# Graph attention with layer norm on one core: other order of the first loads, eight load buffers, masks turned two pairs at a time

## What was changed

The entity matrix is loaded once more, whole and in its natural order (`ent_nat`), as the second load; q is worked out from it, and four small matmuls with the identity put q into the blocks' order (`q_order`). The copy in the blocks' order (`ent_sb`) is loaded by SyncE after x and after the sixth chunk has landed; the first weighted sum waits for it. The x loads no longer wait for the entities. There are eight load buffers. `made_by` gives even numbers, so that pairs are turned, stored and counted two at a time in every fourth step. TensorE asks for q after four pairs and for the highest p after pair 11; VectorE takes three of the eight rows of p from ScalarE, and the entities' sums move from ahead of the first step into steps 8 and 12.

```diff
--- before.py
+++ after.py
@@ -18,7 +18,7 @@
 CHUNK = 4
 CHUNKS = STEPS // CHUNK
 LATE = NB // CHUNK - 1
-RAWS = 5
+RAWS = 8
 RING = 44
 SLOTS = 5
 XS = 4
@@ -56,6 +56,9 @@
 FINISH_AT = {7: 0, 13: 1, 17: 2, 18: 3, 19: 4, 20: 5, 24: 6, 25: 7}
 ROWS = N // 512
 CODES_AT = 7
+PART_AT = (8, 12)
+ENT_AFTER = 5
+ROWS_EARLY = (1, 2, 3)
 
 
 def attention_layernorm(nc, x, adj, ent_blocks, turned_in, weights_in, out):
@@ -95,6 +98,7 @@
         mask = sb("mask", [P, RING // 2, P * T], u16)
         pb = sb("pb", [P, N], fp32)
         ent_sb = sb("ent_sb", [P, NB, F], fp32)
+        ent_nat = sb("ent_nat", [P, NB, F], fp32)
         x_sb = sb("x_sb", [P, NT, F], fp32)
         wts = sb("wts", [P, SLOTS, P * T], fp32)
         xm = sb("xm", [P, XS // 2, P * T], u16)
@@ -112,6 +116,7 @@
         above = sb("above", [P, T, CODES], fp32)
         acc_sb = sb("acc_sb", [P, P * T // 2], fp32)
         wsum_sb = sb("wsum_sb", [P, 2 * P], fp32)
+        q_nat = sb("q_nat", [P, NB], fp32)
         qcol = sb("qcol", [P, NB], fp32)
         qneg = sb("qneg", [P, NB], fp32)
         place = sb("place", [P, NB], fp32)
@@ -171,6 +176,7 @@
         row_ps = misc[:, :].bitcast(bf16)
 
         w_in = sem("w_in")
+        nat_in = sem("nat_in")
         ent_in = sem("ent_in")
         adj_in = [sem(f"adj_in{i}") for i in range(RAWS)]
         late_in = sem("late_in")
@@ -185,6 +191,8 @@
         rep_done = sem("rep_done")
         qcol_step = sem("qcol_step")
         qm_done = sem("qm_done")
+        q_order_mm = sem("q_order_mm")
+        q_ordered = sem("q_ordered")
         qm_mm = sem("qm_mm")
         q_two_done = sem("q_two_done")
         q_diag_done = sem("q_diag_done")
@@ -196,6 +204,7 @@
         pcol_step = sem("pcol_step")
         p_mm = sem("p_mm")
         p_rows = sem("p_rows")
+        p_rows_early = sem("p_rows_early")
         p_top_done = sem("p_top_done")
         p_top_mm = sem("p_top_mm")
         p_all_done = sem("p_all_done")
@@ -262,7 +271,7 @@
             if s < 0:
                 return GROUP_PAIRS
             first = NB - (RING - NB)
-            return min(PAIRS, (s + RING) // 2 if s >= first else GROUP_PAIRS + GROUP_PAIRS * s // first)
+            return min(PAIRS, (s + RING) // 4 * 2 if s >= first else (GROUP_PAIRS + GROUP_PAIRS * s // first) // 2 * 2)
 
         def slot(j):
             return j % (RING // 2)
@@ -284,10 +293,12 @@
         @block.sync
         def _(sp):
             sp.dma_start(w_sb[:, :], weights_in).then_inc(w_in, 16)
-            load_entities(sp, 0)
-            sp.wait_ge(ent_in, 64)
+            sp.dma_start(ent_nat[:, :, :], ent_blocks).then_inc(nat_in, 16)
             for g in range(NG):
                 sp.dma_start(x_sb[:, TILE0[g]:TILE0[g] + SIZES[g], :], rows(x, g)).then_inc(x_in, 16)
+            sp.wait_ge(adj_in[ENT_AFTER], 16)
+            for k in range(2):
+                load_entities(sp, k)
             for g in range(NG):
                 if g < NG - 1:
                     sp.wait_ge(y_done, g + 1)
@@ -339,7 +350,6 @@
 
         @block.scalar
         def _(act):
-            load_entities(act, 1)
             act.wait_ge(const_done, 2)
             act.activation(rstd[:, :], mhalf[:, :], ACT.Exp)
 
@@ -435,7 +445,8 @@
                     p_row(0)
             copy_hist(0)
             for c in range(1, ROWS):
-                p_row(c)
+                if c not in ROWS_EARLY:
+                    p_row(c)
             act.wait_ge(bias_done, 3)
             for g in range(NG):
                 for b in range(NB):
@@ -480,14 +491,14 @@
             dve.wait_ge(wa_done, 1)
 
             def q_columns():
-                dve.wait_ge(ent_in, 64)
-                dve.tensor_tensor(ent_wa2[:, :, :], ent_sb[:, :, :], wa_row[:, 1, :].unsqueeze(1).to_broadcast([P, NB, F]),
+                dve.wait_ge(nat_in, 16)
+                dve.tensor_tensor(ent_wa2[:, :, :], ent_nat[:, :, :], wa_row[:, 1, :].unsqueeze(1).to_broadcast([P, NB, F]),
                                   ALU.mult).then_inc(qcol_step, 1)
                 dve.wait_ge(qcol_step, 1)
-                dve.tensor_reduce(qcol[:, :], ent_wa2[:, :, :], AX.X, ALU.add).then_inc(qcol_step, 1)
+                dve.tensor_reduce(q_nat[:, :], ent_wa2[:, :, :], AX.X, ALU.add).then_inc(qcol_step, 1)
                 dve.wait_ge(qcol_step, 2)
-                dve.tensor_reduce(qm[:, 0:1], qcol[:, :], AX.X, ALU.max).then_inc(qm_done, 1)
-                dve.tensor_scalar(qneg[:, :], qcol[:, :], -1.0, None, ALU.mult).then_inc(qcol_step, 1)
+                dve.tensor_reduce(qm[:, 0:1], q_nat[:, :], AX.X, ALU.max).then_inc(qm_done, 1)
+                dve.tensor_scalar(qneg[:, :], q_nat[:, :], -1.0, None, ALU.mult).then_inc(qcol_step, 1)
                 dve.wait_ge(qcol_step, 3)
                 dve.tensor_reduce(qm[:, 1:2], qneg[:, :], AX.X, ALU.max).then_inc(qm_done, 1)
 
@@ -498,6 +509,9 @@
                 dve.wait_ge(q_two_done, 1)
                 dve.wait_ge(ident_done, 3)
                 dve.tensor_scalar(q_diag[:, :], identf[0:2, 0:2], q_two[:, :], None, ALU.mult).then_inc(q_diag_done, 1)
+                dve.wait_ge(q_order_mm, 1)
+                dve.tensor_copy(qcol[:, :].rearrange("p (r h) -> p h r", h=2),
+                                acc[1][:, 0:NB].rearrange("p (h r) -> p h r", h=2)).then_inc(q_ordered, 1)
                 dve.wait_ge(qg_mm, 1)
                 dve.tensor_copy(qg[:, :], misc[:, P:P + 2]).then_inc(qg_done, 1)
                 dve.wait_ge(qg_done, 1)
@@ -518,6 +532,7 @@
                 dve.scalar_tensor_tensor(qbase[:, :], qstep[:, :], FLOOR - 127.0, qmin_neg[:, :], ALU.mult,
                                          ALU.subtract).then_inc(q_step, 1)
                 dve.wait_ge(q_step, 6)
+                dve.wait_ge(q_ordered, 1)
                 dve.tensor_scalar(key_slope[:, 0:1], qstep[:, :], -1.0, None, ALU.mult)
                 dve.tensor_scalar(key_slope[:, 1:2], qstep[:, :], -ALPHA, None, ALU.mult)
                 dve.tensor_scalar(place[:, :], qcol[:, :], qmin_neg[:, :], qinv[:, :], ALU.add, ALU.mult).then_inc(q_step, 1)
@@ -699,18 +714,25 @@
                 for part in (6, 7, 8):
                     finish(g, part)
 
+            def p_row(c):
+                dve.wait_ge(p_mm, c + 1)
+                if c == ROWS_EARLY[0]:
+                    dve.wait_ge(bias_done, 3)
+                dve.tensor_scalar(pb[:, 512 * c:512 * c + 512], acc[c % 2][:, :], p_scale[:, :], None,
+                                  ALU.mult).then_inc(p_rows_early, 1)
+
             def entity_part(k):
 
                 f = slice(0, Q) if k == 0 else slice(Q, F)
-                dve.tensor_reduce(ent_part[:, f], ent_sb[:, :, f].rearrange("p b f -> p f b"), AX.X, ALU.add).then_inc(part_done, 1)
+                dve.tensor_reduce(ent_part[:, f], ent_nat[:, :, f].rearrange("p b f -> p f b"), AX.X, ALU.add).then_inc(part_done, 1)
 
             q_columns()
             q_scale()
             p_columns()
             p_highest()
             find_shift()
-            for k in range(2):
-                entity_part(k)
+            for c in ROWS_EARLY:
+                p_row(c)
             decode(0)
             take_row(0)
             masked(0)
@@ -723,8 +745,10 @@
                     if g + 1 < NG and b == DECODE_AT:
                         decode(g + 1)
                     exponents(g, b)
+                    if g == 0 and b in PART_AT:
+                        entity_part(PART_AT.index(b))
                     if s == 2:
-                        dve.wait_ge(p_rows, ROWS)
+                        dve.wait_ge(p_rows, ROWS - len(ROWS_EARLY))
                     if b % 2 == 0 and s + 2 < STEPS:
                         masked(s // 2 + 1)
             finish_last()
@@ -742,6 +766,14 @@
                 pe.wait_ge(ident_done, 3)
                 pe.matmul(misc[0:2, 0:P], qm[:, :], identf[:, :], start=True, stop=True).then_inc(qm_mm, 1)
 
+            def q_order():
+
+                for h in range(2):
+                    for c in range(2):
+                        ins = pe.matmul(acc[1][c * P // 2:(c + 1) * P // 2, 16 * h:16 * h + 16], identf[:, h::2],
+                                        q_nat[:, c::2], start=True, stop=True)
+                ins.then_inc(q_order_mm, 1)
+
             def q_to_all():
                 pe.wait_ge(q_diag_done, 1)
                 pe.matmul(misc[:, P:P + 2], onesf[0:2, :], q_diag[:, :], start=True, stop=True).then_inc(qg_mm, 1)
@@ -749,8 +781,10 @@
             def p_row(c):
 
                 pe.wait_ge(pcol_step, 2)
-                if c >= 2:
-                    pe.wait_ge(p_rows, c - 1)
+                if c - 2 in ROWS_EARLY:
+                    pe.wait_ge(p_rows_early, ROWS_EARLY.index(c - 2) + 1)
+                elif c >= 2:
+                    pe.wait_ge(p_rows, 1 + max(0, c - 2 - ROWS_EARLY[-1]))
                 for t in range(4):
```

(21 more changed lines are left out.)

## What the kernel has to compute

```python
Wh = x @ W
We = entity_embs @ W
scores = (Wh @ a1)[:, None] + (We @ a2)[None, :]
e = jnp.where(scores > 0, scores, 0.2 * scores)
e = jnp.where(adj > 0, e, -9e15)
attention = jax.nn.softmax(e, axis=1)
h = jax.nn.elu(attention @ entity_embs + x)
out = layernorm(x + h)          # over the 64 features, eps 1e-5
```

## Where the time went without the edit

| | |
|---|---|
| median of 3 runs | 320.8 us (320.23 to 321.33) |
| profiled execution, its own time | 320.75 us |
| span of its trace | 318.7 us |
| TensorE matmul (PE) busy | 264.8 us, 83% |
| VectorE (DVE) busy | 251.4 us, 79% |
| ScalarE (ACT) busy | 233.7 us, 73% |
| adjacency loads | 16.78 MB, 66.3% of the DMA engines' span |

### One profiled run, no edit

The page is one execution under the profiler, slowest core; times in us unless marked ns, Lnnn a source line. Parts: engine busy times, 40 slices in busy tenths (PEclk is TensorE's granted clock), DMA queues, the critical chain, the costliest instruction groups (busy, mean ns, idle before and its releaser), DMA issues.

```text
span 318.7 us, 8489 instructions
## 1 busy us (share of the span) xinstructions
PE 264.8 (83%) x3612; PEld 134.4 (42%) x3612; DVE 251.4 (79%) x382; ACT 233.7 (73%) x348; POOL 44.2 (14%) x55
## 2 busy tenths in 40 slices
PE   1106889777899999999999999999999987898770
PEld 1005456444575444444444444443443433464350
DVE  1057789534599989999588899998899999799934
ACT  1004269765789898888888989889899787997871
POOL 6004212211111111112100000030000030000201
PEclk9999999989999999999999999999999999999995
DMA  7996999999999999999795566555000000000000
GB/s 90 138 117 138 95 103 106 104 106 105 103 107 104 105 105 105 105 105 80 73 70 38 37 44 48 38 35 66 2 4 2 2 0 2 33 4 3 2 33 16
DMA packets 39652, 20.48 MB, mean 64 GB/s; under 512 B 6016, under 2 KB 38848, under 8 KB 39616
## 3 DMA queue, kind: packets, MB, share of 16 engines
q0 software_dynamic: 33936, 16.78, 66.3%
q1 hardware_dynamic: 3600, 2.66, 3.0%
q10 hardware_dynamic: 2080, 0.52, 0.7%
HBM read 69.24 MB, written 1.05 MB: 221 GB/s over the span
## 4 chain that ended last, share of the span: by engine, by line
PE 53%; DMA 19%; issue 12%; DVE 11%; ACT 3%; POOL 1%; SPq 0%; POOLq 0%; DVEq 0%; ACTq 0%
PE acc L826 26%; DMA raw<-adj_dram 14%; PE acc L829 12%; PE pairs L776 7%; DMA ent_sb<-ent_blocks_dram 5%; PE hist L792 3%; DVE wts L625 2%; DVE xm L618 2%; PE acc L841 1%; ACT wts L372 1%; PE misc L804 1%; DVE wts L484 1%; DVE qcol L487 1%; DVE pcol L540 1%; POOL rstd L316 1%
## 5 line engine op out<-in xcount | busy, mean ns | idle before, releaser
L625 DVE SCALAR_TENSOR_TENSOR wts<-pb,q_bend,xm 128x1024 f32<-128x1024 f32 (+1 forms) x160 | 168.3, 1070 | 32.9 <-PE acc L829 31.9
L372 ACT ACTIVATE wts<-wts,q_bias,unit 128x1024 f32<-128x1024 f32 (+1 forms) x160 | 166.4, 1073 | 12.8 <-DVE wts L625 12.4
L826 PE MATMUL acc<-wts,ent_sb 128*32 128x512 f32 (+1 forms) x1280 | 147.7, 515 | 7.7 <-ACT wts L372 5.6
L829 PE MATMUL acc<-wts,onesf 128*32 128x256 f32 (+1 forms) x1280 | 90.5, 338 | 0.0
L359 ACT COPY mask<-pairs 128x512 int32<-128x512 int32 (+1 forms) x80 | 39.8, 500 | 55.4 <-PE pairs L776 54.7
L829 PEld LDWEIGHTS acc<-wts,onesf 128*32 128x32 f32 x1280 | 44.2, 110 | 67.9 <-issue 56.8
L307 POOL DMA_DIRECT2D raw<-adj_dram x40 | 33.3, 833 | 179.4 <-PE pairs L776 178.5
L776 PE MATMUL pairs<-ident,raw 128*128 128x128 bf16 x512 | 44.4, 233 | 13.0 <-DMA raw<-adj_dram 13.0
L826 PEld LDWEIGHTS acc<-wts,ent_sb 128*32 128x32 f32 x1280 | 35.4, 109 | 28.2 <-ACT wts L372 9.8
L776 PEld LDWEIGHTS pairs<-ident,raw 128*128 128x128 bf16 x512 | 32.0, 104 | 35.5 <-issue 25.9
L618 DVE TENSOR_TENSOR xm<-mask,drow 128x1024 uint16<-128x1024 uint16 (+1 forms) x80 | 46.5, 581 | 0.1
(11 more groups left out here) (116 smaller groups left out, 119.3 us busy)
## 6 DMA issues: line engine op xcount, KB each, us to landing
raw<-adj_dram POOLq DMA_DIRECT2D x24, 512.0 KB, 20.1
raw<-adj_dram POOLq DMA_DIRECT2D x15, 256.0 KB, 6.9
x_sb<-x_dram SPq DMA_DIRECT2D x3, 256.0 KB, 5.7
out_dram<-y SPq DMA_DIRECT2D x3, 256.0 KB, 2.0
ent_sb<-ent_blocks_dram ACTq DMA_DIRECT2D x2, 256.0 KB, 8.2
ent_sb<-ent_blocks_dram SPq DMA_DIRECT2D x2, 256.0 KB, 13.8
x_sb<-x_dram SPq DMA_DIRECT2D x2, 128.0 KB, 6.0
raw<-adj_dram POOLq DMA_DIRECT2D x2, 128.0 KB, 7.9
```

The costliest lines, as they stand in the source:

```text
L372: act.activation(part, part, ACT.Exp, bias=q_bias[:, b:b + 1], scale=unit[:, :]).then_inc(w_done, 1)
L625: dve.scalar_tensor_tensor(wts[:, i % SLOTS, 0:n], pb[:, P * TILE0[g]:P * TILE0[g] + n], q_bend[:, b:b + 1], half_of(xm[:, i // 2 % (XS // ...
L826: pe.matmul(acc[0][to:to + Q, 0:n], ent_sb[:, b, Q * f:Q * f + Q], part[:, n * k:n * k + n], start=(b == 0), stop=(b == NB - 1))
L829: ins = pe.matmul(acc[1][Q * k:Q * k + Q, 0:P * m], onesf[:, 0:Q], part[:, P * t:P * t + P * m], start=(b == 0), stop=(b == NB - 1))
```

## On the chip

Change in run time: -0.62%.

The changed kernel took 318.87 us (median of 4 runs, 318.28 to 319.15) against 320.75 us on the same chip: ratio 0.9938, 95% interval 0.9916 to 0.9961, so 1.9 us faster. In a second comparison, beside the last two experiments, it took 318.66 us against 323.23 us: ratio 0.9871, interval 0.9843 to 0.9898. There the runs of the kernel before spread from 320.8 us (mean granted clock 0.988) to 323.9 us (0.973), while the changed kernel stayed within 318.4 to 319.2 us; the larger ratio holds some of that spread. The traces called before and after are of the first comparison.

A forecast was written before the change was run, and what follows sets the result against it. TensorE was taken to set the pace from 100 us, the adjacency chunk stream before that. Plus 1, minus 3 and minus 1 to 2 us gave about 3.5 us off 320.8: 317.3 us, range 312.5 to 321.5.

The forecast's parts named there:

- The largest term of the forecast's sum: First group: the chunk that bound at 83.68 us is wanted two steps later, perhaps 3 us saved.
- the term that had no row behind it: TensorE over the full stretch: half as many changes between turning, counting and weighing, 1 to 3 us, summed as 1 to 2.
- Half as many changes between kinds of work: TensorE over the full stretch: fewer changes between turning, counting and weighing save 1 to 3 us, summed as 1 to 2.
- The chunk wanted two steps later: First group: two steps are 1.9 us, with the turning and counting beside them perhaps 3 us saved.
- the earlier start: First group: it starts earlier, so more of its steps are done when the binding chunk lands; no size given.
- The stream of chunks about 1 us later: Adjacency stream: 3.3 us recovered against 4.5 us for loading entities twice, so it comes out about 1 us later.
- Closing the hole that the stream had from 20 to 30 us: Stream from 20 to 30 us: eight buffers and an earlier q remove a loss of about 3.3 us.
- The second copy: Entity matrix loaded twice: the additional load costs about 4.5 us of stream.
- The way to slower: Second entity load collides with chunks while two-pair bursts make weighted sums wait for ScalarE: about 323.5 us, chance 0.13 slower.

The follow-up runs named there:

- the last two experiments: On the second comparison's chip: the changed kernel as it is, 318.66 us, and with its second entity load let go after the first chunk, 318.29 us.

## Afterwards

### Why the prediction was right in its direction and range, and wrong in where the gain lay

The forecast was 317.3 us, from 312.5 to 321.5, faster with 0.72. The kernel took 318.87 us against 320.75 us. The largest term of the forecast's sum, 3 us, did not come at all; the direction holds through the term that had no row behind it.

**The main cause.** The gain comes from turning and counting masks two pairs at a time, a pair being two blocks of 128 entities. With pairs one at a time again the changed kernel was level with the kernel before (ratio 1.0008, 0.9980 to 1.0036); with two pairs at a time alone the kernel before reached 0.9887 (0.9846 to 0.9927), and the whole change, on another chip, 0.9871 (0.9843 to 0.9898). The traces show where: in steps 32 to 104, 72 of the 160 steps, TensorE sets the pace, and they took 131.9 us in all six traces with two pairs at a time and 134.3 us in both with one. The new order of loads and the eight buffers added no gain that these runs can tell from none: with them and one pair at a time step 32 ended at 104.8 us, against 103.0 before the change.

**Half as many changes between kinds of work, put at 1 to 2 us in the sum (1 to 3 where it was first named): right, 2.4 us.** No row had priced it, and it turned out to be all there was. The chain on TensorE shows where it comes from (start, length, what), before and then after; `pairs` is turning, `hist` counting, `acc` the weighted sums:

```profile
132.56 0.99 PE acc L826 x8
133.55 0.43 PE acc L829 x8
133.98 0.22 PE hist L792 x4
134.20 0.86 PE acc L826 x8
135.06 0.43 PE acc L829 x8
135.49 0.55 PE pairs L776 x8
136.04 0.33 PE hist L792 x4
136.37 0.86 PE acc L826 x8
...
138.95 0.55 PE pairs L776 x8
139.50 0.99 PE acc L826 x8
```

```profile
135.89 0.43 PE hist L826 x8
136.32 0.86 PE acc L861 x8
137.18 0.43 PE acc L864 x8
137.61 0.86 PE acc L861 x8
138.47 0.43 PE acc L864 x8
138.90 1.00 PE pairs L810 x16
139.90 1.00 PE acc L861 x8
```

Eight turns took 0.55 us, sixteen together 1.00. The eight sums right behind turning took 0.99 to 1.00 us and otherwise 0.86. Counting gained nothing: four counts between sums took 0.22 us, eight 0.43; the 0.33 us at 136.04 are four counts right behind turning. So the cost that does not grow with length stands at the two ends of a turning, about 0.10 us going in and 0.11 to 0.14 coming out, and not between sums and counts. The rows show what sets turning apart: its stationary operand is 128 x 128, that of the sums and counts 128 x 32 (`128*128` and `128*32` in the groups of the profile). Eight turns right behind eight other matmuls of 128 x 128 took 0.45 us (at 147.63 us before the change) and not 0.55. No run varied the shape alone. The page "TensorE: Matmul & The Clock Gate" of the Trainium skill (section "Step-by-step: what each phase is for") says that consecutive matmuls hide one another's drain and an isolated one cannot. Here a short run as such cost nothing, as the counts show, and no run separates drain from other costs of a change.

At 0.24 us a visit, 18 visits fewer in steps 32 to 104 make 4.3 us, an estimate from these rows; TensorE's busy time fell by 3.9 us (133.55 to 129.67), and 2.4 us reached the span. Waits took the rest: that for ScalarE's copy of the sums at the change of group went from 0.7 to 1.7 us, and 0.5 us of waiting for VectorE came in.

**The chunk wanted two steps later, put at 3 us (the earlier start had no figure of its own): wrong, nothing came.** This is the step that failed. The forecast had the adjacency chunk for which TensorE waited last, until 83.68 us, wanted two steps later, and took those two steps as gained. With two pairs alone that wait was gone, as forecast. But TensorE then waited 3.3 us for the chunk before it, until 79.6 us, where it had waited 1.7 us until 78.5: step 20 asks for the second group's last pairs in either order, and the steps ahead of it wait for chunks either way. The waits for chunks came to 7.7 us against 7.8, and step 32 ended at 103.3 us against 103.0.

In the whole change the earlier start was first spent on waiting: the weights were ready at 42.1 instead of 49.7 us, but TensorE stood idle for 17.4 us until the second entity copy was there, and step 0 ended at 59.6 instead of 50.3 us. From there TensorE ran without a wait for chunks and came out 0.9 us behind at step 32. Since it was full from 58 to 88 us, turning two pairs at a time paid in this stretch too: with one pair at a time step 32 ended 0.9 us later still (1.6 us later than in the changed kernel's second trace).

**That wait looks like the culprit and is not.** Letting the second copy load after the first chunk, and not after the sixth, took the wait away and brought 0.4 us (318.29 against 318.66 us, within the intervals); step 32 ended 1.1 and 0.6 us earlier in two pairs of traces. TensorE then waited 10.7 us for adjacency chunks. A wait of 17.4 us on the chain was worth about 1 us at most by step 32 in these traces, because a later limit, the stream of chunks, stood just behind it. In both traces with the early load a later fall of the clock took 1.7 us (see the last section), so the times alone do not settle what the wait is worth.

**The stream of chunks about 1 us later: right by its sum (0.5 us at the 17th of 40 chunks), with both terms too small.** Closing the hole that the stream had from 20 to 30 us was put at 3.3 us; the eighth chunk came 5.9 us earlier (30.6 against 36.5 us), which counts the single large first load of the entities too. The second copy was put at 4.5 us; the next four chunks, beside it, took 6.7 us each where 5.1 us is usual, 6.4 us in all, and without that copy, its operand taken from the other one, the kernel took 6.2 us less than with it loaded early. That the two errors cancelled was luck. The Trainium skill, "DMA: Bandwidth & Descriptors", section "Queues, rings and completion order", states that a DMA engine goes round the queues that have work, a packet at a time; this agrees with the trace, where the chunks slowed for as long as the copy's packets ran (28 to 58 us), though no run here shows the order of packets.

**The way to slower.** It was named as the second load colliding with the chunks while ScalarE held up the sums, about 323.5 us. The collision is real and cost about 6 us, but the closed hole paid for it. The second half did not occur: in steps 32 to 104 TensorE waited for ScalarE only for its copy of the sums at the change of group, 1.7 us in all.

### What to carry to other kernels

On an engine that sets the pace, count how often it changes between kinds of work, not only the work, and read from the chain which changes cost: here those into and out of turning did and those between sums and counts did not. Batching two small jobs into one visit, with buffers that already allow it, took 2.4 us off 134 for one line. When a long wait stands on the chain, look for the limit behind it before pricing its removal; here the load that caused the wait was cheap to wait for, and its traffic was dear, since it delayed the stream that set the pace. Several edits in one change can cancel: putting one back and doing one alone told which of them paid.

### What the runs showed of the hardware

In the changed kernel TensorE had nothing to do from 41.1 to 58.5 us. Its granted clock was at 1.2 GHz, half, from 45.5 to 58 us (mean 0.50), and stayed there after the work came back (0.50 from 58 to 64 us): the first sums of eight took 1.08 and 0.85 us, and 0.43 to 0.57 us once the clock was at 2.4 GHz again.

A drop of the clock need not follow the work alone. From 255 to 263 us the changed kernel and the same kernel with its second entity load let go after the first chunk (the early load) did the same on TensorE, 5.07 of 8 us; then the clock fell in the early load's trace and not in the other's. Their stretches, the early load first:

```profile
255.00:263.00 8.00, 5.07 (x58) 1.78 (x61) 7.79 (x17) 5.28 (x5) 2.61 (x1) 1.00 0.00 0
263.00:267.00 4.00, 4.00 (x30) 1.43 (x26) 4.00 (x5) 2.85 (x3) 0.00 (x0) 0.57 0.02 4
```

```profile
255.00:263.00 8.00, 5.07 (x60) 2.05 (x64) 7.79 (x18) 5.53 (x5) 2.61 (x1) 1.00 0.00 0
263.00:267.00 4.00, 4.00 (x46) 1.66 (x50) 4.00 (x5) 3.23 (x4) 0.00 (x0) 1.00 0.02 4
```

These two are of different chips, but the early load's second trace, on the chip of the changed kernel's, has the same drop (0.57). From step 104 to the last step the early load took 73.4 us in both traces and the changed kernel 71.7 us (a difference of 1.7 us, as large as most of what is told apart here). So the 0.6 to 1.1 us won by step 32 can be lost later to such a drop, and kernels this close are told apart by stretches of the trace as well as by their times.

TensorE lost about 0.10 us going from sums or counts, whose stationary operand is 128 x 32, to turns of 128 x 128, and 0.11 to 0.14 us coming back, at 2.4 GHz. Between sums of 32-bit floats and counts of one-byte floats, both 128 x 32, the chain shows no such loss (four counts 0.22 us, eight 0.43).
